# Attention walk in groups of sixteen edge pairs, seven kept in DRAM, with the weights also in PSUM

### What is the reference?

```python
N, E, H, D = (6250, 100000, 4, 64)       # src, dst have 200000 edges, sorted by dst
feat = (h @ W).reshape(N, H, D)
el = jnp.einsum('nhd,hd->nh', feat, attn_l)
er = jnp.einsum('nhd,hd->nh', feat, attn_r)
e = jax.nn.leaky_relu(el[src] + er[dst], NEG_SLOPE)
emax = jax.ops.segment_max(e, dst, num_segments=N)
ex = jnp.exp(e - emax[dst])
denom = jax.ops.segment_sum(ex, dst, num_segments=N)
alpha = ex / denom[dst]
msg = feat[src] * alpha[..., None]
rst = jax.ops.segment_sum(msg, dst, num_segments=N)
rst = rst + bias.reshape(1, H, D)
out = jax.nn.elu(rst.reshape(N, H * D))
return h + out
```

### What was edited?

The group becomes sixteen pairs, in 52 turns of the loop, with still eight slots (a pair uses slot u % 8). Seven of sixteen pairs are kept, 364 in place of 312, and the pairs stand in list order in place of kept ones first. A separate set of semaphores counts the gathers of kept rows. ScalarE writes the exponential twice: first into the last eight columns of the pair's PSUM bank, which the multiplication now reads, then into SBUF as before, where the matmul's last columns need it. Before the PSUM write it waits until the bank's former sum has been collected.

```diff
@@ -41,14 +41,15 @@
 EB = 256
 NB = math.ceil(E / EB)
 NBP = NB + 2
-UN = 8
+UN = 16
+GS = 8
 RB = 4
 PAIRS = math.ceil((NB + NT - 1) / UN) * UN
 STEPS = PAIRS // UN
-KEPT = (0, 3, 6)
+KEPT = (0, 2, 5, 7, 9, 12, 14)
 LIVE = tuple(u for u in range(UN) if u not in KEPT)
 NKEPT = len(KEPT) * STEPS
-assert NKEPT % UN == 0
+assert UN % GS == 0 and GS % RB == 0
 PCH = math.ceil(PAIRS / P)
 PCOL = PCH * P
 AW = 264
@@ -183,8 +184,8 @@
         acc = acc_flat.rearrange("p (t d) -> p t d", t=NT)
         src_sb = room(PCOL * 2).bitcast(I32)
         dst_sb = room(PCOL * 2)
-        onehot = room(UN * EB).rearrange("p (u j n) -> p u j n", u=UN, j=2)
-        got = room(UN * 2 * AW).rearrange("p (u j n) -> p u j n", u=UN, j=2)
+        onehot = room(GS * EB).rearrange("p (u j n) -> p u j n", u=GS, j=2)
+        got = room(GS * 2 * AW).rearrange("p (u j n) -> p u j n", u=GS, j=2)
         msg = room(RB * 2 * AW).rearrange("p (u j n) -> p u j n", u=RB, j=2)
         wproj = room(KC * AW).rearrange("p (c n) -> p c n", c=KC)
         wraw = room(KC * D).rearrange("p (c n) -> p c n", c=KC)
...
@@ -274,9 +275,7 @@
         def pair_of(i, u):
-            if u in KEPT:
-                return len(KEPT) * i + KEPT.index(u)
-            return NKEPT + len(LIVE) * i + LIVE.index(u)
+            return UN * i + u
         def cols(a, c):
...
@@ -663,12 +662,14 @@
                         act.copy(acc_flat[:, 0:AT], blank[:, 0:1].broadcast_to([P, AT])).then_inc(clear, 1)
                 tag, gw, mw = "gat_walk", AW, MW
-                s_oh, s_t, s_ht, s_b, s_z, s_w, s_m, s_a, s_acc, s_c, s_one, s_low, s_up, s_near = (
-                    sem(tag + "_" + n) for n in ("oh", "t", "ht", "b", "z", "w", "m", "a", "acc", "c", "one", "low", "up", "near"))
-                s_g = [sem(f"{tag}_g{u}") for u in range(UN)]
-                s_ld = [sem(f"{tag}_ld{u}") for u in range(UN)]
-                s_st = [sem(f"{tag}_st{u}") for u in range(UN)]
-                KROUNDS = NKEPT // UN
+                s_oh, s_t, s_ht, s_b, s_z, s_w, s_den, s_m, s_a, s_acc, s_c, s_one, s_low, s_up, s_near = (
+                    sem(tag + "_" + n) for n in ("oh", "t", "ht", "b", "z", "w", "den", "m", "a", "acc", "c", "one", "low", "up",
+                                                 "near"))
+                s_g = {u: sem(f"{tag}_g{u}") for u in LIVE}
+                s_ld = {u: sem(f"{tag}_ld{u}") for u in KEPT}
+                s_keep = [sem(f"{tag}_keep{r}") for r in range(GS)]
+                s_st = [sem(f"{tag}_st{r}") for r in range(GS)]
+                stores = [len(range(r, NKEPT, GS)) for r in range(GS)]
                 near16 = rings[:, 0:PCOL].bitcast(F16)
                 pair_lanes = rings[:, PCOL:PCOL + P].bitcast(F16).rearrange("p (n j) -> p n j", j=2)
                 hot16 = rings[:, PCOL + P:PCOL + P + RB * P].bitcast(BF16).rearrange("p (r n j) -> p r n j", r=RB, j=2)
@@ -677,6 +678,8 @@
                 banks_t = [psum[u % 2][:, 0:EB] for u in range(UN)]
                 banks_e = [psum[2 + u % 2][:, 0:48].rearrange("p (j k h) -> p j k h", j=2, k=3) for u in range(UN)]
                 banks_a = [psum[4 + u % RB] for u in range(UN)]
+                banks_w = [psum[4 + u % RB][:, 512 - 2 * HEADS:512].rearrange("p (j h) -> p j h", j=2) for u in range(UN)]
+                assert mw + 2 * HEADS <= 512
                 def final(i):
                     return isinstance(i, int) and i == STEPS - 1
@@ -694,40 +697,42 @@
                         skip_runtime_bounds_check_because="four tile numbers, each a count of at most NT - 1, in six bits each")[1]
                     return lambda u: eng.snap((words[u // 4] // (1 << (6 * (u % 4)))) % 64)
-                def fetch(pool, u, pair):
+                def fetch(pool, r, pair, landed):
                         for j in range(2):
-                            pool.indirect_dma_start(out=got[:, u, j, :], out_offset=None, in_=table0,
+                            pool.indirect_dma_start(out=got[:, r, j, :], out_offset=None, in_=table0,
                                                     in_offset=bass.IndirectOffsetOnAxis(
                                                         ap=src_sb[:, 2 * pair + j:2 * pair + j + 1], axis=0)
-                                                    ).then_inc(s_g[u], 16)
+                                                    ).then_inc(landed, 16)
                 def fetch_edges(pool):
                         for n in range(NKEPT):
-                            i, u = divmod(n, UN)
-                            wait(pool, s_st[u], 16 * i)
-                            fetch(pool, u, n)
+                            turn, r = divmod(n, GS)
+                            i, k = divmod(n, len(KEPT))
+                            wait(pool, s_st[r], 16 * turn)
+                            fetch(pool, r, pair_of(i, KEPT[k]), s_keep[r])
                         for i in range(STEPS):
                             for u in LIVE:
-                                if i:
-                                    pool.wait_ge(s_m, UN * (i - 1) + u + 1)
+                                if i == 0 and u < GS:
+                                    pool.wait_ge(s_st[u], 16 * stores[u])
                                 else:
-                                    pool.wait_ge(s_st[u], 16 * KROUNDS)
-                                fetch(pool, u, pair_of(i, u))
+                                    pool.wait_ge(s_m, UN * i + u - GS + 1)
+                                fetch(pool, u % GS, pair_of(i, u), s_g[u])
                 def keep_sp(sp):
                         for n in range(NKEPT):
-                            i, u = divmod(n, UN)
-                            sp.wait_ge(s_g[u], 32 * (i + 1))
+                            turn, r = divmod(n, GS)
+                            sp.wait_ge(s_keep[r], 32 * (turn + 1))
                             sp.dma_start(edge_rows[n * EB:(n + 1) * EB, :].rearrange("(j p) d -> p j d", p=P),
-                                         got[:, u, :, :]).then_inc(s_st[u], 16)
-                        for u in range(UN):
-                            sp.wait_ge(s_st[u], 16 * KROUNDS)
+                                         got[:, r, :, :]).then_inc(s_st[r], 16)
+                        for r in range(GS):
+                            sp.wait_ge(s_st[r], 16 * stores[r])
                 def walk_sp(sp):
                         def load(i, u):
-                            wait(sp, s_m, UN * (i - 1) + u + 1)
-                            sp.dma_start(got[:, u, :, :], edge_rows[bass.ds(pair_of(i, u) * EB, EB), :].rearrange(
+                            wait(sp, s_m, UN * i + u - GS + 1)
+                            row = (len(KEPT) * i + KEPT.index(u)) * EB
+                            sp.dma_start(got[:, u % GS, :, :], edge_rows[bass.ds(row, EB), :].rearrange(
                                 "(j p) d -> p j d", p=P)).then_inc(s_ld[u], 16)
                         rolled(sp, STEPS, lambda i: [load(i, u) for u in KEPT])
@@ -740,15 +745,17 @@
                         def widen(i, u):
                             n = UN * i + u
                             act.wait_ge(s_oh, n + 1)
-                            wait(act, s_a, n - UN + 1)
-                            act.copy(onehot[:, u, :, :], hot16[:, u % RB, :, :].rearrange("p n j -> p j n")).then_inc(s_up, 1)
+                            wait(act, s_a, n - GS + 1)
+                            act.copy(onehot[:, u % GS, :, :], hot16[:, u % RB, :, :].rearrange("p n j -> p j n")).then_inc(s_up, 1)
                         def weights(i, u):
                             z = zt[:, u % RB, :, 0:4]
                             act.wait_ge(s_z, UN * i + u + 1)
                             act.activation(z, z, ACT.Relu, scale=-1.0).then_inc(s_low, 1)
                             act.wait_ge(s_low, UN * i + u + 1)
-                            act.activation(msg[:, u % RB, :, D:GW], z, ACT.Exp, scale=-1.0).then_inc(s_w, 1)
+                            wait(act, s_acc, UN * i + u - RB + 1)
+                            act.activation(banks_w[u], z, ACT.Exp, scale=-1.0).then_inc(s_w, 1)
+                            act.activation(msg[:, u % RB, :, D:GW], z, ACT.Exp, scale=-1.0).then_inc(s_den, 1)
                         for u in range(3):
                             widen(0, u)
@@ -781,7 +788,7 @@
                             zsum = zt[:, u % RB, :, :]
                             dve.wait_ge(s_b, UN * i + u + 1)
-                            wait(dve, s_w, UN * i + u - RB + 1)
+                            wait(dve, s_den, UN * i + u - RB + 1)
                             dve.tensor_reduce(zsum, banks_e[u].rearrange("p j k h -> p j h k"), AX_X,
                                               ALU.add).then_inc(s_c, 1)
@@ -791,8 +798,8 @@
                             if u in KEPT:
                                 dve.wait_ge(s_ld[u], 16 * (i + 1))
                             else:
```

(17 more changed lines are left out.)

### Where does the old version spend its time?

One profiled execution on the slowest core, in us unless ns is written; L12 is line 12 of the kernel. 1 busy time (PEld: TensorE's weight loads), 2 busy tenths in 40 slices (PEclk: granted clock), 3 DMA queues, 4 the chain that ended last, 5 costly groups with the idle time before them and its releaser, 6 DMA issues. The chain is left out here.

```text
span 5885.0 us, 110937 instructions
## 1 busy us (share of the span) xinstructions
PE 4615.4 (78%) x24356; PEld 3592.8 (61%) x24357; DVE 3391.3 (58%) x10246; ACT 2834.1 (48%) x6644; POOL 2374.3 (40%) x2057
## 2 busy tenths in 40 slices
PE   2566655558888888887489969999899983599997
PEld 1443332235555555555479948888688873599996
DVE  7798766668888888888745542222522236222222
ACT  0335666665555555555523345555455556233332
POOL 2577777617777777777222200000000004322221
PEclk9799877779999999999589989999999995799998
DMA  4378888725555555555456636766244436466665
GB/s 138 113 215 263 279 280 283 269 104 149 152 148 151 148 151 149 150 151 140 134 163 184 163 95 214 214 212 213 58 130 130 130 109 192 143 181 179 182 182 163
DMA packets 534579, 1001.40 MB, mean 170 GB/s; under 512 B 65943, under 2 KB 412942, under 8 KB 527597
## 3 DMA queue, kind: packets, MB, share of 16 engines
q1 hardware_dynamic: 415100, 650.65, 36.7%
q0 software_dynamic: 112144, 268.88, 16.9%
q10 hardware_dynamic: 7200, 80.28, 3.4%
HBM read 713.62 MB, written 295.09 MB: 171 GB/s over the span
## 5 line engine op out<-in xcount | busy, mean ns | idle before, releaser
L699 POOL DMA_INDIRECT arena<-table,arena x1664 | 1893.7, 1138 | 662.0 <-issue 496.8
L1317 PE MATMUL banks<-parts,a_wide 128*128 128x512 f32 x4900 | 1186.7, 401 | 18.6 <-ACT a_wide L1340 18.6
L878 PE MATMUL banks<-arena 128*128 128x261 f32 x3328 | 990.8, 422 | 230.3 <-DVE arena L816 69.7
L1317 PEld LDWEIGHTS banks<-parts,a_wide 128*128 128x128 f32 x4900 | 926.5, 189 | 241.0 <-ACT a_wide L1340 19.4
L629 PE MATMUL banks<-arena 128*128 128x392 bf16 x2368 | 602.2, 408 | 406.8 <-ACT banks L657 216.6
L1340 ACT CAST a_wide<-arena 128x896 fp32r<-128x896 f16 x700 | 659.2, 942 | 531.3 <-PE banks L1317 515.7
L2063 POOL DMA_INDIRECT expert_in<-arena,slot x147 | 160.8, 1094 | 1675.5 <-DVEq L2008 1634.1
L878 PEld LDWEIGHTS banks<-arena 128*128 128x128 f32 x3328 | 585.9, 196 | 366.4 <-issue 133.9
L2246 ACT ACTIVATE rings<-banks,b_sb 128x128 f32<-128x128 f32 x1296 | 370.4, 369 | 827.3 <-PE banks L2279 827.2
L629 PEld LDWEIGHTS banks<-arena 128*128 128x128 bf16 x2368 | 338.5, 149 | 670.0 <-issue 628.1
L2142 POOL DMA_INDIRECT x_kept<-rings,idx_ring x162 | 251.5, 1552 | 977.3 <-DMA x_kept<-rings,idx_ring 869.3
(11 more groups left out here) (343 smaller groups left out, 5374.4 us busy)
## 6 DMA issues: line engine op xcount, KB each, us to landing
arena<-counts SPq DMA_DIRECT2D x700, 224.0 KB, 2.5
arena<-in_L_ffn_W SPq DMA_DIRECT2D x114, 1024.0 KB, 5.1
edge_rows<-arena SPq DMA_DIRECT2D x312, 264.0 KB, 3.2
arena<-edge_rows SPq DMA_DIRECT2D x312, 264.0 KB
counts<-arena ACTq DMA_DIRECT2D x50, 1568.0 KB, 6.4
arena<-in_L_ffn_w SPq DMA_DIRECT2D x64, 1024.0 KB, 5.2
expert_in<-rings SPq DMA_DIRECT2D x25, 2028.0 KB, 9.1
arena<-table,arena POOLq DMA_INDIRECT x1664, 3.5
```

The costliest lines, as they stand in the source:

```text
L699: pool.indirect_dma_start(out=got[:, u, j, :], out_offset=None, in_=table0, in_offset=bass.IndirectOffsetOnAxis(ap=src_sb[:, 2 * pair + j: ...
L878: last = pe.matmul(banks_a[u][:, 0:mw], onehot[:, u, j, :], msg[:, u % RB, j, 0:mw], start=(j == 0), stop=(j == 1))
L1317: last = pe.matmul(psum[u][:, 0:2 * D], a_wide[:, at:at + P], parts[:, a * 2 * D:(a + 1) * 2 * D], start=(a == 0), stop=(a == NT - 1))
```

### How long did it take before?

| | before |
|---|---|
| median time | 5889.74 us |
| profiled execution: time, span | 5886.74 us, 5885.0 us |
| busy: TensorE, VectorE, ScalarE, GpSimd | 4615.4, 3391.3, 2834.1, 2374.3 us |
| L699 indirect gathers, both parts, 1664 | 1893.7 us busy, 1138 ns each |
| L878 sum by destination, 3328 matmuls | 990.8 us busy, 422 ns each |
| L804 multiplication, 832 | 571.9 us busy, 687 ns each |
| L816 addition of 261 columns from PSUM, 832 | 356.4 us busy, 428 ns each |
| L749 first ScalarE pass on the scores, 832 | 173.6 us busy, 209 ns each |

### Faster or slower?

Faster: a run takes 2.4% less time than it did.

The changed kernel takes 5746.57 us (median of 4 runs, 5739.99 to 5752.72) against 5890.86 us in the same comparison: a ratio of 0.976, 95% interval 0.9736 to 0.9783, or 144.3 us less. The profiled spans differ by 135.5 us, 5885.0 against 5749.5 us.

A forecast was written before the change was run, and what follows sets the result against it. GpSimd's fetches were taken to bound the walk before, VectorE after, at 26.6 us per sixteen pairs: 1383 us against 1500. Then -117 + 10 = -107 us gives 5783 us, 8 in 10 between 5735 and 5832.

The forecast's parts named there:

- GpSimd limits the walk: Attention walk before the change: ten GpSimd fetches per eight pairs at about 1.44 us make the step of some 14.4 us.
- A fetch is held up by a multiplication with two SBUF operands: Walk: a fetch overlapping L804 takes 1.26 us, beside other vector work 0.94; with one operand in PSUM, no hold-up expected.
- 104 more fetches of kept rows: Before the walk: 104 fetches at about 1.4 us take 145 us and just fit GpSimd's 141.4 us of idle time.
- The later start: Start of the walk: 10 us added for starting later, through the last store and reload.
- VectorE's pace: Walk after the change: VectorE sets 26.6 us per sixteen pairs; 52 groups make 1383 us against 1500 before.
- a loop boundary: VectorE between groups in the walk: 0.85 us each, from 58.7 us of waits before L785 in 69 groups.
- leftover waits: VectorE in the walk: about 0.6 us per sixteen pairs, added to 16 x 1.57 and the boundary of 0.85.
- The extra ScalarE pass lies off the path: ScalarE in the walk: an added exponential of about 0.21 us per pair, not before the one the multiplication waits for.
- The feared slowdown through the loop of score, weight and multiplication: Walk: 0.28 us more in each pair's loop costs 832 pairs 233 us, time about 6015 us; slower given 0.03.
- What each part is worth: Walk: were GpSimd's fetches held as before, 18 x 1.5 = 27 us would cost 20 us of the gain.

### Why was the prediction right, and what it had mis-sized?

The main cause: before the change GpSimd's fetches of edge rows set the pace of the attention walk, and the change takes that limit away until VectorE sets it. It does so because the multiplication, reading its weights from PSUM, no longer holds fetches up (0.95 us on average in place of 1.14), and because fewer fetches are left in the walk. Per sixteen pairs GpSimd needed 20 x 1.44 = 28.8 us and now needs 18 x 1.25 = 22.5 us, where VectorE takes 25.9 us. Over 52 groups the walk fell from 1497.6 to 1347.1 us, and the kernel from 5890.86 to 5746.57 us. The prediction was 5783 us with 5735 to 5832 us around it.

- **GpSimd limits the walk: right.** It was busy or in its own issue gaps for 995.7 of 1000 us. With groups of sixteen alone, which relieve VectorE and not GpSimd, the kernel took 5891.5 us against 5890.0.
- **A fetch is held up by a multiplication with two SBUF operands: right.** With weights in PSUM the mean fetch is 0.95 us in place of 1.14. Where both copies were written and the one in SBUF was read, it was 1.17 us and the kernel took 5773.1 us. The Trainium skill, "SBUF — State Buffer", section "Who interferes with whom", says that a VectorE instruction with two SBUF inputs contends with a GpSimd instruction that reads SBUF, and one with at most one SBUF input, outside the 2-port modes, does not; the trace agrees, with 1.26 us for a fetch that begins 0.24 us into such a multiplication and 0.94 to 0.95 us beside one that reads PSUM.
- **104 more fetches of kept rows (those stored to DRAM ahead of the walk) fit into GpSimd's pause before it: right.** The longest wait there fell from 141.4 to 13.2 us. The later start was put at 10 us and was 17.1 us in the profiles; with seven of sixteen kept and the weights read in SBUF it was 9.4 and 14.0 us. But the three other kernels with an unchanged kept share began 2.4 to 8.0 us later than before too, so not all of it is shown to come from the kept rows.
- **VectorE's pace: mis-sized.** This is the term that left the gain at 107 us where 144 were measured. It was taken as 16 x 1.57 + 0.85 + 0.6 = 26.6 us per sixteen pairs: sixteen steps of 1.57 us from one multiplication to the next, a loop boundary, and leftover waits. Measured are 25.9 us, which is 15 steps of 1.58 us on average and one of 2.24 us across the boundary. So the 1.57 us was the right size. The boundary adds 0.66 us to its step, not 0.85, and the 0.6 us of leftover waits, for which the prediction had no row, did not appear. 0.7 us over 52 groups is 36 us, and the walk was that much shorter than forecast, 1347.1 us against 1383. In the profiles the later start took 7 us of this back; the 144 us are a difference of medians, where the profiled spans differ by 135.5 us.
- **The extra ScalarE pass lies off the path: right.** With and without it, at the same SBUF read, the kernel took 5773.1 and 5771.9 us. In these two GpSimd limits; beside the PSUM read, where VectorE limits, the pass was not tested apart. The feared slowdown through the loop of score, weight and multiplication did not come: ScalarE still waits 291.8 of 1000 us for VectorE's scores, and steps between multiplications average 1.58 us.
- **What each part is worth: only half seen.** Without the PSUM read, seven kept pairs in groups of sixteen give 5771.9 us, so the PSUM read adds 25 us to them. 20 were forecast, from 27.0 us per sixteen pairs for GpSimd against 26.6 for VectorE; measured are 26.4 against 25.9. Both sides were some 0.6 us too high, so that the difference came out near is in part luck. The sum did not see the reverse: with the PSUM read and groups of sixteen, the share kept before the change is enough (5736.2 us, against 5746.6 us in another comparison, intervals overlapping). The gains are not additive, since both lift the same limit: in groups of sixteen the PSUM read alone takes 5891.5 to 5736.2 us, the larger kept share alone to 5771.9 us, both together no further than the first. Groups of sixteen, worth nothing alone, are worth 71.5 us beside the PSUM read (5807.8 to 5736.2 us), because VectorE's loop boundaries count only once VectorE limits. The grouping came with another order of the pairs, and the two were not tested apart.

### What carries over to other kernels?

Where two engines run close to each other, write down what each needs per round; the larger sets the time, and a part that relieves the other one shows nothing when tried alone. Before work is moved off GpSimd, look at whether its instructions are stretched by a VectorE operation that reads two SBUF operands: moving a small operand to PSUM did not lengthen the multiplication here and shortened the mean fetch in the walk by a sixth. Unroll a loop further only when the engine whose boundary is seen in the waits is the one that limits.

### What did the runs show of the hardware that was not expected?

- A fetch that begins just after a multiplication with two SBUF operands stands behind it, however early it began. Four pairs from the kernel before (L804 is the multiplication, L699 the fetch):

```profile
1791.85 0.69 DVE L804 TENSOR_TENSOR arena<-arena 128x512 f32<-128x512 f32 x1
1791.90 1.47 POOL L699 DMA_INDIRECT arena<-table,arena  x1 [0.30 <-issue]
...
2250.51 0.68 DVE L804 TENSOR_TENSOR arena<-arena 128x512 f32<-128x512 f32 x1
2251.03 0.98 POOL L699 DMA_INDIRECT arena<-table,arena  x1 [0.30 <-issue]
...
2253.87 0.74 DVE L804 TENSOR_TENSOR arena<-arena 128x512 f32<-128x512 f32 x1
2253.89 0.94 POOL L699 DMA_INDIRECT arena<-table,arena  x1 [0.30 <-issue]
...
2278.89 0.69 DVE L804 TENSOR_TENSOR arena<-arena 128x512 f32<-128x512 f32 x1
2279.22 1.18 POOL L699 DMA_INDIRECT arena<-table,arena  x1 [0.30 <-issue]
```

  The first, second and last end 1.52, 1.50 and 1.51 us after their multiplication began. From 1500 to 2500 us 438 of the 693 fetches began 0.05 to 0.55 us after a multiplication, and all of them ended 1.49 to 1.52 us after its start, whether they took 1.47 or 0.97 us. The nine that began at most 0.02 us after one took 0.94 or 0.95 us, like the third, and there the multiplication was the longer one, 0.73 or 0.74 us in place of 0.69: whichever of the two is first to read holds up the other. A full wait until 0.56 us into the multiplication, and then the 0.94 us of an undisturbed fetch, gives this 1.50; both this and who reads first are worked out from the times, as the trace doesn't name such a wait. In the kernel after, the 87 fetches that began at the same places took 0.94 or 0.95 us.
- This locks the two engines to one rhythm. A held fetch ends 1.50 us after its multiplication began, and with the gap of 0.30 us the next one begins 0.23 us into the next multiplication, 1.57 us later, wherever the first had begun.
- VectorE's 128x256 step on bf16 and f16 operands, 0.28 us and also with two SBUF operands, holds a fetch too, but only one that begins right behind it. With the weights in PSUM and six of sixteen pairs kept (L781 is that step), 26 of 774 fetches took 1.05 to 1.08 us, as here:

```profile
1502.78 0.28 DVE L781 TENSOR_TENSOR rings<-rings 128x256 bf16<-128x256 f16 x1
1502.81 1.07 POOL L702 DMA_INDIRECT arena<-table,arena  x1 [0.30 <-DVE arena L811]
```

- Halving the number of VectorE's loop boundaries was worth more than the waits at them. With groups of eight, the weights in PSUM, that wait is 0.85 us, the step across the boundary is 0.86 us longer than the other steps, and those are longer too than with groups of sixteen, 1.60 against 1.58 us on average. Groups of sixteen took 73.7 us off the walk, 1.4 us for each one removed, with the order of the pairs changed too.
- Reading the broadcast weights from PSUM didn't lengthen the 128x512 multiplication: 683 ns against 687. The Trainium skill, "VectorE: DVE Perf Modes", section "The TRN2 errata", has (N + 151) / 0.96 ns for an fp32 tensor_tensor add, 691 ns for 512 elements; the multiplications of this trace, 687 and 683 ns, agree within 1.2%.
